# Gate product, LayerNorm 2 transposes and last FFN evictions moved in a fused 8-core layer

### What does this kernel compute?

```python
x = L0_attn_x                                   # (32, 2048, 1024) f32
# first block, called as x = x + block(_layernorm(x))
xn = _layernorm(x, norm1_w, norm1_b)
gate, gate_gate = split(xn @ gate_w + gate_b, 2)        # 1024 -> 2 x 1024, silu on both
u  = xn * silu(gate) @ state_w + state_b
Bm = silu(gate_gate) @ state_w + state_b
delta  = softplus(mean(xn @ state_w + state_b, axis=-1, keepdims=True))
y = scan(h = exp(-delta) * h + delta * Bm * u)          # along the sequence
x = x + y @ out_w + out_b
x2 = _layernorm(x, norm2_w, norm2_b)
x = x + gelu(x2 @ mlp_w1 + mlp_b1) @ mlp_w2 + mlp_b2    # 1024 -> 4096 -> 1024
# second block
z = _layernorm(x)
x = x + (silu(z @ wg.T) * (z @ wu.T)) @ wd.T            # 1024 -> 3072 -> 1024, int weights / 127
```

### What does the change do?

Group 0's gate product is issued on VectorE ahead of group 1's LayerNorm 1 (it was behind it). The four LayerNorm 2 transposes of group 0 go into four banks, two after gate tile 13 and two after gate tile 14 of group 1, and ScalarE evicts them in the same places; before, all four followed gate tile 15 through two banks. In the last group ScalarE evicts four FFN gate tiles ahead of the second half's LayerNorm 3 rows, and VectorE computes hidden tiles 0 and 1 before and after that half's reciprocal root. The second output half of the last `ffn_down` runs all depths for token rows 0 and 1 first, then all for rows 2 and 3. `pair(...)` is fetched again where a run of gates begins on an odd tile.

```diff
--- before.py
+++ after.py
@@ -337,7 +337,7 @@
             def gate_groups(g, groups, rhs, bank_wait):
                 for i in groups:
                     bank_wait(i)
-                    if i % 2 == 0:
+                    if i % 2 == 0 or i == groups[0]:
                         w = pair("G", g, i // 2)
                     fm_group(i % 8, w, 1024 * (i % 2), rhs, p_g)
 
@@ -376,6 +376,15 @@
 
                 t.wait_ge(a_xT, 8)
                 gate_groups(1, groups, XT1, bank_wait)
+
+            def first_x2_transposes(taus):
+                for tau in taus:
+                    t.wait_ge(v_x2h, tau + 1)
+                    t.wait_ge(a_g, 16 + 8 + tau + 1)
+                    for c in range(KD):
+                        ins = t.transpose(pt[tau][:, c * P:(c + 1) * P], HB[:, tau * D + c * P:tau * D + (c + 1) * P],
+                                          IDB[:, :])
+                    ins.then_inc(p_x2T, 1)
 
             def delta(g, rhs):
                 fm_group(7, WMB, 0, rhs, p_dl)
@@ -569,6 +578,11 @@
                     t.wait_ge(v_h, 24 * g + k + (NHALF if g == LAST else 0))
 
                 for h in range(2):
+                    if g == LAST and h == 1:
+                        for tp in range(2):
+                            for jj in tm_half("FD", g, h, 6, p_fd, p_fdw, bank_wait, hid_wait, (tp,)):
+                                pass
+                        return
                     for jj in tm_half("FD", g, h, 6, p_fd, p_fdw, bank_wait, hid_wait):
                         if g + 1 < NPE and h == 1 and jj == 3:
                             t.wait_ge(v_fd, 8 * g + 4)
@@ -582,9 +596,11 @@
             t.wait_ge(v_u, 8)
             delta(1, XT1)
             out_proj(0)
-            second_gates(range(6, 16))
-            t.wait_ge(a_g, 16 + 10)
-            transposes(HB, (0, 1), v_x2h, 0, p_x2T, a_x2T, 0)
+            second_gates(range(6, 14))
+            first_x2_transposes((0, 1))
+            second_gates((14,))
+            first_x2_transposes((2, 3))
+            second_gates((15,))
             for g in range(NG):
                 mlp1(g)
                 if 0 < g < NG - 1:
@@ -665,11 +681,11 @@
                     ac.activation(Y[:, c * G:(c + 1) * G], HS[c % 2][:, :], AF.Identity).then_inc(a_y, 1)
                     ac.activation(HC[:, c:c + 1], HS[c % 2][:, G - 1:G], AF.Identity).then_inc(a_hc, 1)
 
-            def evict_x2T(g, banks):
-                for tau in range(NT):
+            def evict_x2T(g, taus):
+                for tau in taus:
                     ac.wait_ge(p_x2T, 4 * g + tau + 1)
                     ac.activation(BT3[:, :, tau * P:(tau + 1) * P],
-                                  pt[banks[tau % len(banks)]].rearrange("p (k t) -> p k t", k=KD), AF.Identity).then_inc(a_x2T, 1)
+                                  pt[tau].rearrange("p (k t) -> p k t", k=KD), AF.Identity).then_inc(a_x2T, 1)
 
             def transpose_xn(g):
                 for tau in range(NT):
@@ -755,8 +771,11 @@
             carry_out(0, range(8))
             evict_gate(1, range(6))
             delta(1)
-            evict_gate(1, range(6, 16))
+            evict_gate(1, range(6, 14))
             evict_x2T(0, (0, 1))
+            evict_gate(1, (14,))
+            evict_x2T(0, (2, 3))
+            evict_gate(1, (15,))
             decay(1)
             ac.wait_ge(d_cb, 16 * 6)
             for g in range(NG):
@@ -775,12 +794,13 @@
                 else:
                     last_ln3_apply(0)
                     evict_last_zT(0, (0, 1))
+                    last_ffn_gate(range(4))
                     last_ln3_apply(1)
-                    last_ffn_gate(range(7))
+                    last_ffn_gate(range(4, 7))
                     evict_last_zT(1, (6, 7))
                     last_ffn_gate(range(7, KF + NHALF))
                 if g + 1 < NPE:
-                    evict_x2T(g + 1, (0, 1, 2, 3))
+                    evict_x2T(g + 1, range(NT))
                 elif g + 1 < NG:
                     transpose_x2(g + 1)
 
@@ -997,12 +1017,16 @@
                     seq(ins)
                     r = R3[:, 2 * half:2 * half + 2]
                     seq(dv.tensor_scalar(VE[:, 0:2], AG3[:, 4 * half + 1:4 * half + 4:2], EPS, None, ALU.add))
+                    if half == 1:
+                        last_hidden((0,))
                     rsqrt(r, VE[:, 0:2], 2)
+                    if half == 1:
+                        last_hidden((1,))
                     dv.scalar_tensor_tensor(NB3[:, 2 * half:2 * half + 2], AG3[:, 4 * half:4 * half + 4:2], -1.0, r,
                                             ALU.mult, ALU.mult).then_inc(v_ln3, 1)
 
-            def last_hidden():
-                for q in range(KF + NHALF):
+            def last_hidden(qs):
+                for q in qs:
                     dv.wait_ge(p_f, 48 * LAST + 2 * q + 2)
                     dv.wait_ge(a_fg, 24 * LAST + q + 1)
                     if q < 2 * NHALF:
@@ -1031,8 +1055,8 @@
 
             seq(dv.memset(MAGIC[:, :], 0x5f3759df))
             ln1(0)
+            gated(0)
             ln1(1)
-            gated(0)
 
             for j in range(4):
                 dv.wait_ge(d_sw[j], 16)
@@ -1081,7 +1105,7 @@
                     out_ln2(g + 1)
                 else:
                     last_mlp2_ln3()
-                    last_hidden()
+                    last_hidden(range(2, KF + NHALF))
                 ffn_out(g, 0)
                 if g + 1 < NG:
                     add_mixer(g + 1)
```

### What did one profiled run look like?

How to read it: one execution, slowest core, us unless ns; L and a number is a source line. 1 busy time by engine, 2 the same in 40 slices (tenths; PEclk the granted TensorE clock), 3 DMA queues, 4 the chain that set the end, 5 groups by cost and what they waited for, 6 DMA issues and landing times.

```text
span 4961.7 us, 63701 instructions; the slowest of 8 cores (4950.1 to 4961.7 us)
## 1 busy us (share of the span) xinstructions
PE 4906.7 (99%) x23056; PEld 2244.8 (45%) x23056; DVE 1863.3 (38%) x3018; ACT 1068.9 (22%) x1658; POOL 125.5 (3%) x241
## 2 busy tenths in 40 slices
PE   7999999999999999999999999999999999999999
PEld 3444444444444444444444444444444444444445
DVE  6244342443424434144351434515244242443411
ACT  3222213222122211222112221121211212112021
POOL 0111110000000000000000000000000000000000
PEclk9999999999999999999999999999999999999999
DMA  9999999989785866757657476675666656566653
GB/s 250 172 144 189 165 170 228 178 218 212 203 195 148 196 157 151 199 143 202 151 164 197 130 216 151 178 179 147 190 161 186 166 161 182 162 187 149 161 157 123
DMA packets 383261, 870.45 MB, mean 175 GB/s; under 512 B 191984, under 2 KB 192112, under 8 KB 378736
## 3 DMA queue, kind: packets, MB, share of 16 engines
q1 hardware_dynamic: 179520, 697.48, 48.3%
q0 software_dynamic: 34128, 124.27, 16.3%
q10 hardware_dynamic: 169312, 44.63, 6.5%
HBM read 874.08 MB, written 77.64 MB: 192 GB/s over the span
## 4 chain that ended last, share of the span: by engine, by line
PE 96%; DMA 2%; issue 1%; DVE 1%; ACTq 0%; ACT 0%; SPq 0%; DVEq 0%; POOL 0%; POOLq 0%
PE ps L322 61%; PE ps L471 30%; PE ps L433 4%; DMA BT<-HID 1%; DMA X<-x_in 1%; PE ps L518 1%; ACTq L683 0%; PE ps L333 0%; DMA W<-w_G 0%; DVE HID L834 0%; DVE TMP L828 0%; ACT BT L671 0%; DVE BN L810 0%; SPq L250 0%; DVE GTGG L884 0%
## 5 line engine op out<-in xcount | busy, mean ns | idle before, releaser
L322 PE MATMUL ps<-BT,W 128*128 128x512 bf16 x10112 | 2191.7, 379 | 8.0 <-DMA BT<-HID 6.0
L471 PE MATMUL ps<-W,HID 128*128 128x512 bf16 x7168 | 1553.6, 379 | 0.0
L322 PEld LDWEIGHTS ps<-BT,W 128*128 128x128 bf16 x10112 | 989.9, 98 | 1203.6 <-issue 14.2
L471 PEld LDWEIGHTS ps<-W,HID 128*128 128x128 bf16 x7168 | 701.2, 98 | 844.2
L1019 DVE SCALAR_TENSOR_TENSOR HID<-ps,FS 128x512 bf16<-128x512 f32 x360 | 247.6, 691 | 797.4 <-PE ps L322 754.6
L322 PE MATMUL ps<-GTGG,W 128*128 128x512 bf16 x2048 | 448.0, 380 | 9.0 <-DVE GTGG L884 3.3
L720 ACT ACTIVATE HID<-ps,CBM 128x512 bf16<-128x512 f32 x512 | 344.6, 689 | 494.2 <-PE ps L322 493.9
L322 PE MATMUL ps<-XT,W 128*128 128x512 bf16 x1920 | 418.8, 380 | 1.4 <-ACT XT L607 1.4
L741 ACT ACTIVATE FS<-ps 128x512 f32<-128x512 f32 x360 | 213.2, 597 | 915.4 <-PE ps L322 914.9
L968 DVE TENSOR_TENSOR X<-X,ps 128x512 f32<-128x512 f32 x120 | 77.1, 684 | 725.2 <-PE ps L471 725.2
L322 PEld LDWEIGHTS ps<-GTGG,W 128*128 128x128 bf16 x2048 | 200.6, 98 | 253.0 <-issue 13.8
(11 more groups left out here) (101 smaller groups left out, 1657.3 us busy)
## 6 DMA issues: line engine op xcount, KB each, us to landing
W<-s_M SPq DMA_DIRECT2D x407, 512.0 KB, 5.1
W<-s_F SPq DMA_DIRECT2D x304, 512.0 KB, 3.7
W<-s_FD SPq DMA_DIRECT2D x152, 512.0 KB, 3.9
W<-s_G SPq DMA_DIRECT2D x120, 512.0 KB, 4.9
W<-w_M POOLq DMA_DIRECT2D x105, 512.0 KB, 12.4
W<-w_F POOLq DMA_DIRECT2D x80, 512.0 KB, 7.3
W<-s_S SPq DMA_DIRECT2D x60, 512.0 KB, 11.9
W<-s_O SPq DMA_DIRECT2D x60, 512.0 KB, 4.0
```

Source lines behind the costliest of these rows:

```text
L322: ins = t.matmul(ps[bank][:, :], w[:, c0 + k * P:c0 + (k + 1) * P], rhs[:, k * G:(k + 1) * G], start=(k == 0), stop=(k == KD - 1))
L471: ins = t.matmul(ps[i % 8][:, :], HID[:, k * G + tau * P:k * G + (tau + 1) * P], w[:, 512 * kk:512 * (kk + 1)], start=(k == 0), stop=(k == ...
```

### How long did it take before?

| what | value |
|---|---|
| time, median of 3 runs | 4963.27 us |
| profiled execution | 4963.24 us; span of its slowest core (core 3) 4961.7 us |
| spans of the 8 cores | 4950.1 to 4961.7 us |
| busy: TensorE, VectorE, ScalarE | 4906.7 us (99%), 1863.3 us (38%), 1068.9 us (22%) |
| VectorE's gate product (L884) | 2.29 us each, x15 |
| TensorE wait for VectorE's scan input (L908) | 3.0 us in 2 waits |
| core 3, 160 to 4800 us | TensorE busy 4633.3 of 4640.0 us |

### What did the forecast say?

TensorE, busy 99% of the span, was taken to set the time, so only its gaps could be regained: 0.2 + 4.4 + 5.3 + 0.2 = 10.1 us, from 4963.3 to 4953.2; predicted 4953.5 us, 8 in 10 between 4949.5 and 4958.5.

### Did it help?

The edit hardly moved the run time (-0.26%).

The changed kernel takes 4949.2 us where the kernel before takes 4962.2 us, medians of 5 and 9 executions; the ratio is 0.9974, with a 95% interval of 0.9963 to 0.9986, or 6.9 to 18.4 us less, 12.9 us in the middle. Executions in which a die ran at a lower clock are left out of both, and single cores are taken only from dies at full clock. The forecast was 4953.5 us, 4949.5 to 4958.5.

The account below looks back on a forecast made before the run.

Parts of the forecast that it names:

- The last group: Last group's 48 half-width matmuls: start 3.70 us late, 1.71 us lost to slow pace; 5.3 us of gain counted.
- The transposes of LayerNorm 2: Group 0, 148.70 to 153.70 us: TensorE does only transposes, then slow matmuls; 6.85 us in all, 4.4 us gained.
- the 1.85 us for a slow clock behind the gap: The 256 matmuls after group 0's LayerNorm 2 transposes take 57.10 us, at full pace 55.25; 1.85 us counted.
- The gate product: Start, state stage: TensorE some 4.7 us early, then waits about 3.3 us for state-weight means, probably restarts slowly; 0.2 us kept.
- 1.4 us if the clock held: Start, delta product: 1.4 us of the 4.7 us kept, not 0.2, if TensorE's clock holds through the wait.
- The early stores of the last half: Final half: rows 0 and 1 stored early, last matmul and last two evictions stay; 0.2 us gained.
- The way to slower that was named: State-weight means late from VectorE, LayerNorm 3's transposes held up by two hidden products, new gaps exceeding old: 4966 us.

### Why was the prediction right in its direction and size, and where its terms missed?

The forecast added up 10.1 us of gain from 4963.3 us, and set the time at 4953.5 us. Measured were 12.9 us less (6.9 to 18.4) on the slowest core and 9.7 us less on the mean of the cores, 4954.9 to 4945.2 us. The main cause is two gaps of TensorE that are gone, with the slow clock behind them: one in the last group (5.8 us on average) and one at the first MLP product (3.3 us). Neither comes back as a wait elsewhere: the long middle between them took 4609.5 us before and 4610.1 after. Together they are 9.1 of the 9.7 us.

- The last group was forecast at 5.3 us: a wait of 3.70 us and a slow restart. It is the largest part. From the first half-width FFN matmul to the last down product the kernel before took 90.89 us on average, the changed one 85.11, and with that move alone it was 85.11 on all 8 cores. The term was 0.5 us too small, since it was read on one core: on six cores 5.3 to 5.5 us were lost, on two 6.7, where the restart stayed slow for longer (48 matmuls in 8.2 us, not 7.07). The cause is ScalarE's place in its order: with its order alone changed the stretch is 85.11 us too. The first four gate tiles had waited behind the LayerNorm 3 rows and a table load of 1.28 us, and the rows behind VectorE's statistics.
- The transposes of LayerNorm 2 were forecast at 4.4 us. Here the step that failed is the 1.85 us for a slow clock behind the gap, counted as if every core paid it. The gap gave 2.7 us on every core, about as forecast. The clock gave 1.3 to 1.7 us on three cores and nothing on five, 0.6 us on average. The core that the forecast read was one of the three, and even there the loss is 1.7 us by starts (56.94 us to the next product, and 55.25 in the changed kernel): the other 0.16 of the 1.85 came from taking the slow product to its modelled end, which lies behind the start of the next. With the transposes moved alone the stretch with both is 3.3 us shorter, and the product behind them takes 55.25 us on all 8 cores. The Trainium skill, page "TensorE: Matmul & The Clock Gate", section Part 1, says that the number of slow matmuls at the start of one kernel varies from run to run. Between cores of one run the traces agree: behind the same gap of about 1.5 us, with transposes before it, three of eight cores were slow.
- The gate product was forecast to gain 4.7 us at the state stage and to keep 0.2 us, because TensorE would then wait 3.3 us for the state-weight means and probably restart slowly, or 1.4 us if the clock held. The wait came, 2.9 us on average; the slow restart came on two cores of eight, and the delta product started 1.1 us earlier (81.24 to 80.15 us). With this move alone the wait was 2.4 to 4.1 us, the delta product took 3.4 to 3.6 us on four cores, and the output product began at 116.89 us where it had begun at 116.81. In the full change it began at 115.85. That is less than the 1.25 us by which this start differs between kernels that leave it alone. With the gate move taken out of the change the cores were still 10.0 us shorter than those of the kernel before, so it carries nothing that can be measured. The means were ready at 79.9 us on average, and at 80.7 with this move alone, where 80.7 was forecast.
- The early stores of the last half were forecast at 0.2 us. From the last down product to the end it took 45.83 us before and 45.54 after, the same with that move alone, but 45.67 with the transposes alone moved, so a gain of 0.1 to 0.3 us can't be told from none.
- The way to slower that was named, new gaps that exceed the old ones, did not come about: the new wait ahead of the delta product is 2.9 us on average where the one that went was 3.7, and the LayerNorm 3 rows were ready 2.5 us before their transposes.

That the sum of 10.1 us comes so near the 9.7 of the mean core is in part luck: the transposes got 1.1 us too much and the last group 0.5 too little, and the start and the middle of the run moved by 1.0 and 0.6 us against each other.

What the forecast left out is the middle of the run. From the second MLP product of group 0 to the last group the cores need 4606 to 4620 us, depending on waits for DMA transposes, and they turn up on other cores in other runs. The slowest core of the kernel before had this wait (us in total, times, longest us),

```profile
PE ps L322 <- DMA BT<-HID: 6.0, 2, 5.5
```

and the slowest of the changed kernel this one:

```profile
PE ps L322 <- DMA BT<-HID: 5.8, 2, 5.5
```

They are equal but for 0.2 us, so they cancel in these two profiles. The time is that of the slowest of eight, though, and the 3 us between 9.7 on the mean core and 12.9 in the time are no more than the interval allows. Whether a part of them is real stays open.

### What carries over to other kernels?

Where an engine has a short task that frees the bottleneck and a long one whose input comes late anyway, put the short one first, and look for what then becomes the next wait of the bottleneck: here one reordering gave 5.8 us, while another only moved its wait to the next product. To hide transposes and their evictions, place them among independent matmuls; more PSUM banks behind the last gate matmul gave nothing (36.04 us where it was 36.09). Read gains of a few microseconds stage by stage on all cores: one core's clock or one core's waits can be off by 1.7 to 14 us.

### What did the runs show of the hardware?

The same gap at the same place lowers TensorE's clock on some cores only. Behind about 1.5 us of waiting ahead of the first MLP product, cores 2, 3 and 7 of the kernel before took 56.6 to 56.9 us for 256 matmuls and the other five 55.0 to 55.3; the granted clock from 150 to 160 us was 0.83 on core 3 and 1.00 on core 4. Behind the wait of 3.70 us in the last group, 30 of 32 cores in the four kernels that have it restarted slow, and their stretch to the last down product took 90.3 to 91.9 us; on two it took 88.96, with the clock at its full level. Ahead of the delta product, waits of 0.93 to 3.26 us left eight matmuls at 1.89 us on ten cores, and behind one of 4.09 us they took 3.37 to 3.57 us on six, in the changed kernel and with the gate move alone. ScalarE's table load took 1.28 us, and it stood in TensorE's wait when it came behind the LayerNorm 3 rows.
